# Values product in two row halves of the array, output projection once per tile

## The edit

Each key head's values product becomes two matmuls with 64 contraction rows, one for each sequence, in the two row halves of the array, and they write to two PSUM banks: the scores' bank and the next one. The transposed probabilities need no zeros and are copied in one instruction. All heads are made together at the end of a step, after the scores have been read, and are scaled in one run of eight. The quantised heads of a whole tile are kept, and the output projection is one run of 32 matmuls in step j = 2, with one addition to the residual.

```diff
-        pT = sb("pT", [P, 4, 2, P])
+        pT = sb("pT", [P, 4, P])
-        catq = sb("catq", [P, 8, P], BF16)
+        catq = sb("catq", [P, 32, P], BF16)
...
-        def values_bank(t, half):
-            return bank[Y_BANK if half and t < 2 else V_BANK]
+        def value_heads(lc):
+            return banks[:, S_BANK:V_BANK + 1, 64 * lc:64 * lc + 64]
...
-                def scale_cat(half):
+                def scale_cat():
                     if not has(t2, j2):
                         return
-                    act.wait_ge(pv_done, by(8, t2, 2 * j2 + half + 1))
+                    act.wait_ge(pv_done, by(4, t2, j2 + 1))
                     t3, j3 = back(t, j, 3)
                     act.wait_ge(quant_step, by(20, t3, 5 * j3 + 5))
-                    for i in range(4):
-                        lc = 4 * half + i
-                        last = act.activation(cat[:, lc, :], values_bank(t, half)[:, i * P:i * P + P], ACT.Copy,
+                    for lc in range(8):
+                        last = act.activation(cat[:, lc, :].rearrange("p (b s) -> p b s", b=2), value_heads(lc), ACT.Copy,
                                               scale=inv_smooth[:, 8 * j2 + lc:8 * j2 + lc + 1])
                     last.then_inc(cat_scaled, 1)
...
-                    tb = bank[T_BANK[1]][:, :].rearrange("p (g n) -> p g n", g=4)
-                    act.activation(pT[0:64, :, 0, :], tb[0:64], ACT.Copy)
-                    act.activation(pT[64:128, :, 1, :], tb[64:128], ACT.Copy).then_inc(pT_ready, 1)
+                    act.activation(pT[:, :, :].rearrange("p g n -> p (g n)"), bank[T_BANK[1]][:, :], ACT.Copy)\
+                       .then_inc(pT_ready, 1)
...
-                if j > 0:
-                    scale_cat(0)
...
-                scale_cat(1)
+                scale_cat()
                 tanh("late")
...
-                if has(t3, j3):
-                    dve.wait_ge(o_done, by(4, t3, j3 + 1))
...
+                if has(t3) and j3 == 3:
+                    dve.wait_ge(o_done, by(1, t3, 1))
+                    dve.wait_ge(r_in, by(16, t3, 16))
+                    dve.wait_ge(x1_kept, by(1, t3 - 1, 1))
+                    dve.scalar_tensor_tensor(x1[:, :], bank[S_BANK][:, 0:H], out_scale[:, :], xres[:, :],
                                              ALU.mult, ALU.add).then_inc(o_added, 1)
...
+                def values():
+                    pe.wait_ge(pT_ready, by(4, t2, j2 + 1))
+                    pe.wait_ge(v_ready, by(4, t2, j2 + 1))
+                    pe.wait_ge(cat_scaled, by(4, t3, j3 + 1))
+                    pe.wait_ge(soft_step, by(16, t1, 4 * j1 + 2))
+                    if j3 == 3:
+                        pe.wait_ge(o_added, by(1, t3, 1))
+                    for g in range(4):
+                        for b in range(2):
+                            rows = slice(64 * b, 64 * b + 64)
+                            last = nc.tensor.matmul(bank[S_BANK + b][:, P * g:P * g + P], vals[rows, j2, g * P:g * P + P],
+                                                    pT[rows, g, :], start=True, stop=True)
                     last.then_inc(pv_done, 1)
...
                 if has(t1, j1):
                     pe.wait_ge(qkT_ready, by(12, t1, 3 * j1 + 3))
-                    t4, j4 = back(t, j, 4)
-                    pe.wait_ge(o_added, by(4, t4, j4 + 1))
+                    pe.wait_ge(cat_scaled, by(4, t3, j3 + 1))
+                    pe.wait_ge(o_added, by(1, t3 - 1, 1))
...
                 feed("fill")
-                if has(t2, j2):
-                    values(0)
...
                 if has(t2, j2) and j == 3:
-                    values(1)
-                if has(t3, j3):
-                    pe.wait_ge(quant_step, by(20, t3, 5 * j3 + 5))
+                    values()
+                if has(t3) and j3 == 3:
+                    pe.wait_ge(quant_step, by(20, t3, 20))
...
-                    for i in range(8):
-                        last = nc.tensor.matmul(bank[S_BANK][:, 0:H], catq[:, i, :], w_proj[:, 8 * j3 + i, :],
-                                                start=(i == 0), stop=(i == 7))
+                    for i in range(32):
+                        last = nc.tensor.matmul(bank[S_BANK][:, 0:H], catq[:, i, :], w_proj[:, i, :],
+                                                start=(i == 0), stop=(i == 31))
                     last.then_inc(o_done, 1)
...
+                if j == 2:
+                    feed("late")
                 if has(t2, j2) and j != 3:
-                    values(1)
-                feed("late")
+                    values()
+                if j != 2:
+                    feed("late")
```

More of the change, by code:

```diff
@@ L181, in bass_xattn_moe @@
         yout = sb("yout", [P, H])
-        bank = [es.enter_context(nc.psum_tensor(f"bank{i}", [P, 512], F32)) for i in range(8)]
+        banks = es.enter_context(nc.psum_tensor("bank", [P, 8, 512], F32))
+        bank = [banks[:, i, :] for i in range(8)]
         P_BANK, T_BANK, S_BANK, V_BANK, H_BANK, Y_BANK = (0, 1), (2, 3), 4, 5, 6, 7
@@ L326, in residual @@
             def residual(t):
-                sp.wait_ge(o_added, by(4, t - 1, 4))
+                sp.wait_ge(o_added, by(1, t - 1, 1))
                 sp.dma_start(xres[:, :], x[bass.ts(t, P), :]).then_inc(r_in, 16)
@@ L420, in setup_later @@
                     load_attn(3, TX, wqxT, 1024, 1024)
-                if (t, j) == (0, 0):
-                    made(pool.memset(pT[:, :, :, :], 0.0))
                 if (t, j) == (0, 1):
@@ L536, in step @@
                 if ffn(t - 1) and not last_tile(t - 1) and j == 3:
-                    pool.wait_ge(o_added, by(4, t - 1, 4))
+                    pool.wait_ge(o_added, by(1, t - 1, 1))
                     pool.wait_ge(out_ready, by(1, t - 2, 1))
@@ L581, in evac_values @@
                     act.wait_ge(proj_done, by(16, t, 4 * j + 4))
-                    act.wait_ge(pv_done, by(8, t - 1, 2 * j + 2))
+                    act.wait_ge(pv_done, by(4, t - 1, j + 1))
                     sc = sigma[:, TV:TV + 1] if j < 2 else 1.0
@@ L644, in step @@
                     t3, j3 = back(t, j, 3)
-                    act.wait_ge(pv_done, by(8, t3, 2 * j3 + 2))
-                    tb = bank[T_BANK[1]][:, :].rearrange("p (g n) -> p g n", g=4)
-                    act.activation(pT[0:64, :, 0, :], tb[0:64], ACT.Copy)
-                    act.activation(pT[64:128, :, 1, :], tb[64:128], ACT.Copy).then_inc(pT_ready, 1)
+                    act.wait_ge(pv_done, by(4, t3, j3 + 1))
+                    act.activation(pT[:, :, :].rearrange("p g n -> p (g n)"), bank[T_BANK[1]][:, :], ACT.Copy)\
+                       .then_inc(pT_ready, 1)
                 if has(t + 1) and j == 2:
@@ L663, in step @@
                                    ACT.Copy).then_inc(condT_ready, 1)
-                if j == 0:
-                    scale_cat(0)
                 if ffn(t - 2) and j == 0:
@@ L808, in step @@
                 if has(t3, j3):
-                    t4, j4 = back(t, j, 4)
                     clip, binade, magic, push, pull = quantise(
                         quant_step, t3, cat[:, :, :].rearrange(flat), catm[:, :, :].rearrange(flat),
-                        catq[:, :, :].rearrange(flat), 20, 5 * j3,
-                        lambda: dve.wait_ge(o_done, by(4, t4, j4 + 1)))
+                        catq[:, 8 * j3:8 * j3 + 8, :].rearrange(flat), 20, 5 * j3,
+                        lambda: dve.wait_ge(o_done, by(1, t3 - 1, 1)))
                 def head_stats(blk):
@@ L919, in rank_before @@
                     if due:
-                        dve.wait_ge(const_step, 18)
+                        dve.wait_ge(const_step, 17)
                         dve.wait_ge(gate_step, by(17, t - 2, 7))
@@ L979, in step @@
                 if has(t3, j3):
-                    dve.wait_ge(cat_scaled, by(8, t3, 2 * j3 + 2))
+                    dve.wait_ge(cat_scaled, by(4, t3, j3 + 1))
                 clip()
@@ L1114, in step @@
                 if ffn(f) and j == 2:
-                    dve.wait_ge(o_added, by(4, f, 4))
+                    dve.wait_ge(o_added, by(1, f, 1))
                     dve.wait_ge(ln2_pow, by(2, f - 1, 1))
@@ L1270, in spread @@
                             pe.wait_ge(condT_ready, by(1, t, 1))
-                    elif q == 1 and t == 2:
-                        pe.wait_ge(cat_scaled, by(8, 1, 4))
                     elif q == 1 and not last_tile(t - 2):
@@ L1300, in step @@
                     pe.wait_ge(s_up, 32)
-                    pe.wait_ge(const_step, 18)
+                    pe.wait_ge(const_step, 17)
                     pe.wait_ge(pad_zeroed, 2)
@@ L1366, in step @@
                 if has(t2, j2) and j == 3:
-                    values(1)
-                if has(t3, j3):
-                    pe.wait_ge(quant_step, by(20, t3, 5 * j3 + 5))
+                    values()
+                if has(t3) and j3 == 3:
+                    pe.wait_ge(quant_step, by(20, t3, 20))
                     if t3 == 0:
```

(9 more changed lines are left out.)

## The computation

```python
scores = jnp.einsum('bsghd,btgd->bghst', q, k) * scale
p = jax.nn.softmax(scores, axis=-1)
core = jnp.einsum('bghst,btgd->bsghd', p, v)          # xout likewise, from the condition
cat = jnp.concatenate([core, xout], axis=-1)          # 2 * 16 heads * 128
catq = _div_clamp_fp8(cat, proj_smooth)
x = x + jnp.einsum('bsi,oi->bso', catq, wproj) * (proj_in_scale * proj_w_scale)
x = x + ffn(layernorm(x))
```

## Where the time went without the edit

| | us |
|---|---|
| median of 2 runs | 335.42 (334.43 to 336.42) |
| profiled execution | 332.48 |
| its span, slowest core | 330.6 |
| TensorE matmul busy | 269.7 (82%) |
| VectorE busy | 237.6 (72%) |
| ScalarE busy | 182.0 (55%) |
| GpSimd busy | 178.2 (54%) |
| values product, line 1220 | 35.5 busy |
| output projection, line 1374 | 17.0 busy, idle before it 5.8 |

### Profiler output for the unedited kernel

The page is one execution under the profiler, slowest core; times in us unless marked ns, Lnnn a source line. Parts: engine busy times, 40 slices in busy tenths (PEclk is TensorE's granted clock), DMA queues, the critical chain, the costliest instruction groups (busy, mean ns, idle before and its releaser), DMA issues.

```text
span 330.6 us, 5553 instructions; the slowest of 8 cores (326.8 to 330.6 us)
## 1 busy us (share of the span) xinstructions
PE 269.7 (82%) x1684; PEld 206.7 (63%) x1684; DVE 237.6 (72%) x746; ACT 182.0 (55%) x422; POOL 178.2 (54%) x346
## 2 busy tenths in 40 slices
PE   0003487988868789879899999898989998999996
PEld 0001153755546466748786878587868787997995
DVE  3018674698999698999977688999664859656442
ACT  1001265795655679585865585858654757741220
POOL 4023469668696879459283744581836463223041
PEclk9999967999978799999999999999999999999999
DMA  6309999999200001000000000100000000000000
GB/s 123 39 0 80 132 181 341 276 245 195 39 0 0 2 2 49 0 2 1 2 0 3 0 18 1 33 2 1 3 0 2 16 0 18 2 2 0 2 18 16
DMA packets 12509, 15.24 MB, mean 46 GB/s; under 512 B 992, under 2 KB 9920, under 8 KB 12480
## 3 DMA queue, kind: packets, MB, share of 16 engines
q0 software_dynamic: 6336, 5.24, 13.1%
q1 hardware_dynamic: 6144, 9.64, 9.8%
HBM read 19.60 MB, written 0.52 MB: 61 GB/s over the span
## 4 chain that ended last, share of the span: by engine, by line
PE 36%; POOL 16%; issue 16%; DVE 15%; DMA 8%; ACT 7%; POOLq 0%; SPq 0%; ACTq 0%; DVEq 0%
PE bank L1247 10%; PE bank L1198 5%; PE bank L1259 5%; DMA w_kv<-in_wkvT 4%; DMA w_attn<-in_wvT 4%; PE bank L1331 4%; DVE stats L823 3%; PE bank L1206 3%; PE bank L1220 3%; POOL rstd L504 3%; POOL raw L510 2%; POOL rstd L503 2%; PE bank L1165 2%; POOL act_ff L468 2%; ACT raw L702 1%
## 5 line engine op out<-in xcount | busy, mean ns | idle before, releaser
L1206 PE MATMUL bank<-w_attn,xp 128*128 128x512 f16 x192 | 53.8, 407 | 13.0 <-DVE xs L777 5.1
L468 POOL TENSOR_TENSOR act_ff<-gu,combs 128x256 f32<-128x256 f32 x28 | 21.0, 748 | 68.5 <-DVE gu L866 56.9
L1247 PE MATMUL bank<-xnT,w_up 128*128 128x128 f32 x448 | 54.2, 275 | 0.0
L1247 PEld LDWEIGHTS bank<-xnT,w_up 128*128 128x128 f32 x448 | 53.2, 192 | 0.8
L823 DVE BATCH_NORM_STATS2 stats<-raw 128x6 f32<-128x128 f32 x192 | 40.9, 277 | 8.2 <-ACT raw L574 7.8
L604 ACT ACTIVATE cat<-bank,inv_smooth 128x128 bf16<-128x128 f32 x128 | 36.2, 365 | 9.3 <-PE bank L1220 6.7
L574 ACT ACTIVATE raw<-bank 128x512 f32<-128x512 f32 x48 | 29.3, 611 | 17.6 <-PE bank L1198 8.7
L1206 PEld LDWEIGHTS bank<-w_attn,xp 128*128 128x128 f16 x192 | 19.0, 106 | 31.4 <-issue 15.5
L566 ACT ACTIVATE qkT<-bank,vec,ln_scale 128x512 f32<-128x512 f32 x48 | 38.1, 797 | 0.3
L1220 PE MATMUL bank<-pT,vals 128*128 128x256 f32 x128 | 35.5, 405 | 0.0
L1165 PEld LDWEIGHTS bank<-ident,raw 128*128 128x128 f32 x192 | 24.7, 147 | 16.4 <-issue 7.1
(11 more groups left out here) (133 smaller groups left out, 468.9 us busy)
## 6 DMA issues: line engine op xcount, KB each, us to landing
w_kv<-in_wkvT SPq DMA_DIRECT2D x4, 512.0 KB, 13.2
w_proj<-in_wprojT POOLq DMA_DIRECT2D x4, 512.0 KB, 17.6
w_up<-in_w1T SPq DMA_DIRECT2D x1, 1760.0 KB, 17.2
w_up<-in_w3T SPq DMA_DIRECT2D x1, 1760.0 KB, 22.7
w_down<-in_w SPq DMA_DIRECT2D x1, 1664.0 KB, 26.0
w_attn<-in_wqT POOLq DMA_DIRECT2D x2, 512.0 KB, 9.4
w_attn<-in_wqxT POOLq DMA_DIRECT2D x2, 512.0 KB, 20.0
xin<-in_x SPq DMA_DIRECT2D x4, 128.0 KB, 4.0
```

Source lines behind the costliest of these rows:

```text
L1206: last = nc.tensor.matmul(dst, xp[:, ty, part, c, :], w_attn[:, c, at:at + BLK], start=(c == 0 and part == 0), stop=(c == KC - 1 and part ...
L1247: last = nc.tensor.matmul(dst, w_up[:, w, c, at:at + P], xnT[:, fu % 2, c, :], start=(c == 0), stop=(c == KC - 1))
```

## Measured

The kernel now needs 4.3% more time.

The changed kernel takes 348.89 us against 335.48 us, each a median, of 11 and 10 runs: a ratio of 1.043 (1.038 to 1.048), 13 to 14 us slower. The forecast was 337 us.

The account below looks back on a forecast made before the run. TensorE was taken as nearly always busy in the second half, with a loop through ScalarE binding where it waits or evictions come last; 335.4 - 4.5 + 5 + 4 + 1 - 4 gave about 337 us, range 325 to 347.

Parts of the forecast that it names:

- the largest chance (0.41): Whole kernel: within 2% of the time before 0.41; faster by over 2% 0.26, slower by over 2% 0.33.
- what a tile's run of 32 costs: Step where a tile's projection grows from 1.04 to about 3.9 us and values wait for VectorE's add: +4 us.
- the new wait: Values product waits for VectorE's add, which came 3 us after the projection: about 1 us a tile, +4 us.
- the 24 further matmuls: At the drain they stand behind the last quantisation: +2.6 us, with earlier steps shorter by 1.8 us: +1 us.
- The row halves: Values product on TensorE: paired matmuls save 14 us if weight loads overlap; 9 counted, halved for even odds: -4.5 us.
- The eight scalings: Step's end: four more scalings at 0.29 us delay raw's eviction by 1.1 us, unhidden in perhaps five of sixteen steps: +5 us.
- The tail: Drain: 24 more matmuls behind the last quantisation, +2.6 us, less 1.8 us from shorter earlier steps: +1 us.
- The credits: One pT copy removed (0.6 us a step) and twelve VectorE adds (0.48 us each), mostly off the path: -4 us.

## Afterwards

### Why the prediction was wrong

The forecast was 337 us with a range of 325 to 347 us; the kernel took 348.9 us. The middle value lay on the right side, but its size, 1.6 us, was far too small, and the largest chance (0.41) stood on a change within 2%.

**The main cause.** In the step j = 2 of each tile, the whole tile's output projection (32 matmuls, 3.66 us where one quad's took 1.04) is followed by VectorE's one addition, and then by the values product, which now writes to the bank that the addition reads. TensorE has next to nothing else to do until that chain is through. Cut at the 16 row maxima of the scores, one a step, the three intervals that hold these steps in tiles 0 to 2 grew from 49.0 to 59.4 us, 10.5 of the 16.6 us between the two profiled spans. With 24 of the 32 matmuls left out they stayed at 59.5 us, as the product then waited up to 4.0 us for an addition that VectorE reaches only at its step's end, and then ran at half the clock. With the projection in another bank they took 56.3 us, and with both they took 48.9 us and the kernel 339.7 us in place of 348.9 (three quarters of the projection are left out there). So two things stand one behind the other there, and each hides the other.

**The step that failed: what a tile's run of 32 costs.** The forecast counted only the new wait, about 1 us a tile, and booked the 24 further matmuls (2.6 us) as moved and not added, except at the end of the program. The wait was of the length forecast, 0.67, 1.36 and 0.56 us in the profile. Taking the shared bank away brought 2 to 7 us, by how it is counted (344.2 us for 348.9; 2.1 us from the second row maximum to the end, median of eight cores), where the forecast had 4. The booking was wrong. With the merged projection put alone into the kernel before, the time rose by 1.9% (1.0 to 2.9), with the three intervals 6.3 us longer and the eleven other intervals between row maxima only 1.1 us shorter, although some 7.8 us of matmuls (3 tiles of 2.6 us) had left them. Work that is moved out of steps which another engine sets, into a step which TensorE sets, is added work.

**The row halves.** The forecast gave even odds that weight loads of the two halves overlap. They do: the product takes 1.16 us with its tail where two halves of 1.03 and 1.08 stood, which is 12 us over 16 steps of TensorE's time (1.09 from its start to the next group's, against 1.84). It counted 4.5 us of gain at the end after the odds; putting the full-height product back into the changed kernel made it 352.8 us, about 4 us slower, and from the second row maximum to the end 1.5 us slower (283.1 for 281.6, median of eight cores). So, with the single copy of the probabilities in it, 1.5 to 4 us of the 12 reach the kernel's time, where the forecast gave 9 of 14 if the halves overlap. That the term, halved for the odds, still comes near is luck: the overlap held in full, and the share that counts was set too high. The Trainium skill, TensorEngine Tiling (Array Packing), PSUM Bottleneck, says that tiling speeds up TensorE and not the evictions from PSUM. The trace agrees: ScalarE still needs 2.1 to 2.2 us for eight scalings behind a 1.16 us product, and VectorE waited 18.8 us for them where it had waited 4.3.

**The eight scalings.** The forecast put +5 us on four more scalings between the product and the next eviction. Made as four instructions of two heads each, they left the kernel at 345.9 us, 3 to 4 us faster. So the size held about. The forecast had them delay ScalarE's next eviction of `raw`; in the one interval where their cost can be read off directly, it came by another path. From the fifth row maximum to the sixth, 13.3 us before, 15.4 changed and 13.5 with four scalings, that eviction starts 6.9 us behind the fifth maximum before and 7.4 changed, and the sixth maximum doesn't wait for it: it stands behind VectorE's quantisation of the heads. The changed kernel, and then the one with four scalings:

```profile
117.23 0.43 DVE L769 TENSOR_SCALAR cat<-cat 128x1024 bf16<-128x1024 bf16 x1 [3.57 <-ACT cat L602]
117.31 1.88 POOL L402 TENSOR_SCALAR_AFFINE_SELECT expert_rows<-expert_rows 32x1792 bf16<-32x1792 bf16 x1
...
117.70 1.78 DVE L773 TENSOR_SCALAR catm<-cat 128x1024 uint16<-128x1024 uint16 x1
...
119.27 1.75 POOL L404 TENSOR_SCALAR_AFFINE_SELECT expert_rows<-expert_rows 32x1792 bf16<-32x1792 bf16 x1
...
119.52 1.78 DVE L777 TENSOR_SCALAR catm<-catm 128x1024 bf16<-128x1024 bf16 x1
```

```profile
118.72 0.43 DVE L771 TENSOR_SCALAR cat<-cat 128x1024 bf16<-128x1024 bf16 x1 [2.97 <-ACT cat L602]
...
119.18 0.43 DVE L775 TENSOR_SCALAR catm<-cat 128x1024 uint16<-128x1024 uint16 x1
...
119.64 0.43 DVE L779 TENSOR_SCALAR catm<-catm 128x1024 bf16<-128x1024 bf16 x1
...
119.72 1.88 POOL L402 TENSOR_SCALAR_AFFINE_SELECT expert_rows<-expert_rows 32x1792 bf16<-32x1792 bf16 x1
```

VectorE starts 7.6 us behind the fifth maximum, and 7.0 with four scalings (6.5 before), and by that delay two of its instructions fall beside two of GpSimd's and take 1.78 us each in place of 0.43. (Before, and with four scalings, two others met them, and took 1.4 to 1.6 us in place of 0.7.) About half of the 2.1 us is the later start, and the rest this meeting.

**The tail.** Forecast: +1 us, from 24 more matmuls less what the steps before save. Measured, from the last row maximum to the end: +3.5 us, of which 3.0 left with the 24 matmuls; with the merged projection alone it was +1.5. In the last step with scores ScalarE's eviction stands behind the product's scalings, and TensorE waits and then runs slowly. The changed kernel's timeline:

```profile
285.93 2.14 ACT L602 ACTIVATE cat<-bank,inv_smooth 128x128 bf16<-128x128 f32 x8
...
287.93 2.40 ACT L565 ACTIVATE qkT<-bank,vec,ln_scale 128x512 f32<-128x512 f32 x3
...
288.88 0.63 PE L1151 MATMUL bank<-ident,raw 128*128 128x128 f32 x4 [2.15 <-ACT qkT L565]
...
290.38 2.87 PE L1315 MATMUL bank<-qkT 128*128 128x64 f32 x16 [0.20 <-ACT qkT L565]
...
293.04 3.73 PE L1233 MATMUL bank<-xnT,w_up 128*128 128x128 f32 x16
```

The table of two stretches, with the engines' busy times and, third from the end, the granted clock:

```profile
285.00:290.00 5.00, 2.45 (x18) 1.67 (x16) 3.00 (x15) 4.86 (x14) 2.75 (x6) 1.00 0.08 26
290.00:297.00 7.00, 6.67 (x35) 6.12 (x33) 3.28 (x10) 0.91 (x3) 0.00 (x0) 0.59 0.01 2
```

From 285 to 290 TensorE was busy for half of the time; from 290 to 297 it was granted 0.59 of full speed, mostly the lower of its levels, 1.2 GHz in place of 2.4. The scores took 2.87 us and not 1.90, the feed-forward unit 3.73 and not 1.95: 2.8 us for two groups. The kernel before has no slice under nine tenths of the clock this late. The forecast had no term for this. It isn't what lengthens the tail, though: with the 24 matmuls left out the same stretch ran at 0.52 of the clock, and the tail was back within 0.5 us of before. It belongs to the last interval between row maxima, 11.0 us before and 12.3 changed. The late product brings it and not the eight scalings alone: the stretch stayed at full clock with the merged projection alone, and fell to 0.50 with four scalings.

**The credits.** The forecast took off 4 us for the copy of the probabilities and the twelve additions that the change removes. They are gone (VectorE's busy time fell from 237.6 to 231.2 us, ScalarE's from 182.0 to 171.2), but the eleven intervals where they would count took 169.3 us for 168.5. The eight scalings hide some gain there: with four of them these intervals took 166.5. No run took the credits alone, so what they are worth stays open.

**The sum.** Counted from the second row maximum to the end (median of eight cores), the change costs 13.7 us: 267.9 before, 281.6 changed. The run of 32 alone costs 6.9, the scalings 4.2 (the half of them that was taken out), the shared bank 2.1, and the row halves give 1.5 back: 11.7 us, though such effects needn't add up. What stays open is the rest, and how much of each is the lower clock.

### What to carry to other kernels

Ask of moved work which engine sets the step that it leaves and the step that it enters; between steps with different limits, a move is a cost. When one bank is handed from a matmul run to another engine's read and then to the next product, that reader's place in its own stream becomes a part of TensorE's path: put the read early in that stream, or give the run another bank. When taking out a suspected cost changes nothing, look for the wait that has grown into its place before calling the cost innocent, and take out both. When the start of a program varies from core to core, compare kernels from a mark behind it.

### What the runs showed of the hardware

Sixteen fp32 matmul records of 64 rows and 128 columns, in pairs on the two row halves and in two banks, pass in 1.16 us with their weight loads, against 1.90 us for sixteen full-height ones of 64 columns, though a load of 64 rows is recorded as long as one of 128 (188 and 190 ns): weight loads of the two halves overlap too. After a pause of 3.98 us, the same product took 2.08 us at a granted clock of 0.50, so a wait on TensorE was paid once as idle time and again at a lower granted clock. Two VectorE instructions on 128x1024 elements of two bytes took 1.78 us each while GpSimd ran its selects on `expert_rows`, and 0.43 us just ahead of them.
